# A fused attention and mixing block whose eight streams of steps are interleaved in a new order

## The chip, the cores and the metric

The kernel runs on all eight cores of one Trainium2 chip. All cores execute the same program on different parts of the tokens. The metric is device time in microseconds (us) of the slowest core.

Engine names: PE is TensorE's matmuls, PEld its weight loads, DVE is VectorE, ACT is ScalarE, POOL is GpSimd, SP is SyncE, which issues most copies. A matmul or transpose writes PSUM, eight banks of 512 columns in float32.

## The reference

Input is one sequence of 4096 tokens with 256 features. The output is the input plus causal self-attention of its layer norm, plus a channel mix of the layer norm of that:

```python
x = x + attn(layernorm(x), wq, wk, wv, wo)      # 16 heads of 16, causal, softmax in float32
x = x + ffn(layernorm(x), W_r, W_k, W_v, mu_r, mu_k)
# ffn: xr, xk mix each token with the one before it by mu_r, mu_k;
#      sigmoid(xr @ W_r) * (relu(xk @ W_k) ** 2 @ W_v)
```

The weights of queries and keys are scaled so that scores are large, and the softmax needs the true maximum of each row.

## The kernel before, in words

Each core computes the keys and values of all 4096 tokens for itself and the output of its own 512 or so queries (eight runs of 62 and a small one of 17, called mini). Nothing is exchanged between cores.

Work is cut into steps, and each step belongs to one of eight streams, whose steps have a fixed order (`make_streams`):

- `l`: loads on SP: weights (`w_load`), the eight chunks of 512 tokens (`x_load`, line 517), the queries' tokens (`xqp_load`, line 509), mask rows of the keys (`rows_load`, line 525).
- `k`: for each chunk of keys: statistics on DVE (`stats`, line 787), their power on POOL (`rstd`), scaling on POOL (`scale`, line 619), transposes on PE (`xturn`, line 1008), the projection (`project`, two steps, line 1022). The result is split in a high half (ACT, line 705) and a low half (DVE, line 855), and copied into the key tensor by DMA (`bands`, line 465; high halves on SP's queue, low ones on POOL's). For chunks 6 and 7 these copies are six separate steps (`band`).
- `q`: the same for the queries, with their own weights (`wturn`, line 988; `xturn`, line 1003; `project`, 1022; `project_mini`, 1032).
- `v`: 32 `value` steps (line 1041), each copied out by ACT.
- `m`: the row maxima. There are four ranges R of queries and four groups g of heads, 16 units. Each has up to 18 `max` steps: PE computes a bank of scores (line 1059, 972 for the causal part) from one half e of the rows of the array, and DVE reduces it (line 873, or 871 for the step "rest", which covers what is over behind whole chunks). Then `negmax` (DVE 880, POOL), `turn_max` (a transpose on PE, line 1071) and `m_load`, copies on SP (lines 554 and 557) that place the maxima as extra rows of the queries.
- `s`: `score` steps (line 1100): scores with the maximum already subtracted, then the exponential on ACT (line 730) into one of six buffers.
- `p`: `pv` steps (line 1134): probabilities times values into one PSUM bank, and `ctx_out`, which copies a unit's context out.
- `f`: the rest of each tile of tokens: `late_load` (seven copies, lines 543 to 546), `ctx_turn`, `back`, `attn`, `turn2`, `mix`, `up`, `gate`, `down` (lines 1150 to 1200), `out`.

`ORDER` is a string of 855 letters. `make_plan` reads it from left to right and takes the next step of the stream that the letter names. The resulting plan is one list, and each engine and each queue executes its part of every step in the order of this list. So the string sets the order on all engines at once, and which steps stand behind a waiting one. Any string with the same count of each letter computes the same result, if no step stands ahead of one that it needs.

The plan also sets the PSUM banks: ahead of the first score, TensorE steps take seven banks in turn; from then until the last context they take three, since four belong to the scores. A step waits until the engine that reads its bank has released the step three (or seven) before it. The score steps use two pairs of banks in turn, and wait for the exponential two scores back.

Of the kernel before, what the change touches and what calls it, by code (L numbers as in the profile page):

```python
# [189 lines left out]

ORDER = (
    "llllkkllkllklkqlkkllvkkkkqkklvqkklqkkqkkqkkkvkkqkkvkqkkqkvqqqqvvlvqkkkvlkkvvvkmmmmlkmlmkkkkkvmvmkvmv",
    "mmkmkmmmmkmkmmmvkkvvkkmmkmmvmmvkmmmmkmkkvfmkmmmkkmmmmmmmkkkvmmkmmvmmvvmmsvmssmvsmsmmpvpmsmmpmsmsvmkv",
    "kmmmlpsskmmfpmmsslmppmspmssmmpmmsppkmmskmmpsmsvmmmssmmppmmkmssmmpmmspvmssmmmpmmppvmmmmmsvmsmfsmmpffp",
    "msmsmmfsmmsmpfmmkfmmkfffpmkmsmmfmsmsmpmmvmsmsmpmpmfkmssmmmpmmsfmsvmssmmpmfkmmsfmmmsmmkpmfmssfmmpkmps",
    "mfsmfmpfvvsmsmffpsskmmppmmfmmfpmsmmplmsmmfffmsmsmmmvmmfsmsmmpmmsmpmmsmpsmsmmpmsmmfspmpmssmmpmfmmmsmm",
    "pmsmsmmsmmpmsmmpmssmmvmsmsmmpmmmsmpmmsvfpmmmmsmfpsmsmmpmfffsmsmpmmssmmpmmssmpmmsfmsmsmpmmfmmpmssmpmm",
    "smpmsmmfsmmmsmsmmpmsmmpmmsmpmsmmspmpmssmmpmmsvmsmsmmpmmsmsmpmssmmpmsfmmfmmmsmmpmmssmpmmsfmssmmpmmspm",
    "pmsmfpmmssmmpmsmsmpmsmsmmpmmsmpmsmmsffmmmmspsmmsmpmmsmsppmsmsmmpmmsmsmpmmsmssmmpmsmsmmpsfmsmmpmmsmpm",  # L200
    "mfffmsmsffsspspspfsspspsspfsfspsspspssffpppffffffffffff",
)

# [1095 lines left out]
```

How the kernel before makes its waits and increments, by code:

```python
        def wait_released(eng, step):  # L432
            eng.wait_ge(released_by[step[0]], number[step] + 1)
# [34 lines left out]
        def wait_bands(eng, which):  # L468
            part = part_of[which]
            eng.wait_ge(high_placed[part], 16 * 4)
            eng.wait_ge(low_placed[part], 16 * 2)
            eng.wait_ge(rows_placed[part], 16 * 2)
# [27 lines left out]
        @block.sync  # L501
        def _(sp):
            for step in plan:
                kind = step[0]
                if kind == "w_load":
                    name = step[1]
                    sp.dma_start(raw[name], a[name].rearrange("(k p) c -> p k c", p=P)).then_inc(raw_loaded[name], 16)
                elif kind == "xqp_load":
                    sp.dma_start(xqp, a["xqp"]).then_inc(xqp_loaded, 16)
                elif kind == "xq_load":
                    t = step[1]
                    sp.wait_ge(v_ready, FREED_CHUNKS * TB)
                    if number[step] >= 2:
                        sp.wait_ge(x2_ready, number[step] - 1)
                    sp.dma_start(xq[0:tokens_of(t), number[step] % 2], a["xq"][0:tokens_of(t), t]).then_inc(xq_loaded[t], 16)
# [12 lines left out]
                elif kind == "bands":  # L528
                    which = step[1]
                    sp.wait_ge(hi_ready, number["project", which, 1] + 1)
                    if which == "q":
                        sp.wait_ge(hi_mini_ready, 1)
                    for band in (0, 2) if which == "q" else (0, 1):
```

## Time and profile before

| | |
|---|---|
| times of three runs | 338.82, 342.79, 366.79 us (median 342.79) |
| the profiled execution | span 339.7 us on its slowest core, 334.8 to 339.7 over the cores; of its time only the span is recorded |
| PE busy | 308.0 us (91%) |
| DVE busy | 249.8 us (74%) |
| ACT busy | 215.5 us (63%) |
| POOL busy | 72.9 us (21%) |
| costliest groups | DVE 873 (row maxima) 181.0 us, ACT 730 (exponentials) 162.3, PE 1059 (scores for maxima) 86.4, PE 1134 (values) 86.1, PE 1100 (scores) 69.0 |

The busy shares are averages over stages with different limits. Until about 45 us keys and queries are prepared, until about 85 us maxima, projections and values are mixed, until about 303 us maxima, scores and value products are mixed, and the rest is the last unit and the last tile of tokens. Matmuls are pipelined and several run at once in different parts of the array, so PE can be busy and still have room.

### The profile page before, as it was taken

How to read it: one execution, taken by the hardware profiler on the slowest of the kernel's cores; microseconds unless marked ns; L12 is line 12 of the kernel's file. 1: busy time of each engine (PE TensorE's matmuls, PEld its weight loads, DVE VectorE, ACT ScalarE, POOL GpSimd, SP SyncE). 2: the span in 40 equal slices, each digit the busy share in tenths (PEclk: the TensorE clock that was granted, in tenths of full speed). 3: DMA queues.
4: the chain of work that ended last, by engine and by line, in shares of the span. 5: the costliest groups of instructions: out<-in, count | busy, mean ns of one | idle time of the engine just before them, and what ended most of it. 6: DMA issues, size and time to landing. Idle time of an engine off the chain costs nothing.

```text
span 339.7 us, 15506 instructions; the slowest of 8 cores (334.8 to 339.7 us)
## 1 busy us (share of the span) xinstructions
PE 308.0 (91%) x6776; PEld 212.1 (62%) x6776; DVE 249.8 (74%) x538; ACT 215.5 (63%) x317; POOL 72.9 (21%) x213
## 2 busy tenths in 40 slices
PE   8759999999999998999798999899998898878995
PEld 8335665556767764666556666566776666665773
DVE  2697289987757797889688798888998888960022
ACT  1324443436757684686566777788787787878932
POOL 5189345631312102021100101010102001010010
PEclk9979999999979999999999999999999999999999
DMA  6997799783140000014000000000000000000000
GB/s 172 265 207 182 116 136 199 110 174 64 50 77 18 4 7 17 2 34 88 17 4 19 5 5 4 2 5 4 19 4 17 7 2 4 4 5 13 8 4 15
DMA packets 10274, 17.76 MB, mean 52 GB/s; under 512 B 2410, under 2 KB 5434, under 8 KB 10186
## 3 DMA queue, kind: packets, MB, share of 16 engines
q1 hardware_dynamic: 9040, 14.23, 19.4%
q0 software_dynamic: 1024, 2.47, 4.3%
q8 instruction: 54, 0.88, 1.2%
q14 instruction: 12, 0.10, 0.1%
q10 hardware_dynamic: 144, 0.07, 0.1%
HBM read 9.02 MB, written 0.53 MB: 28 GB/s over the span
## 4 chain that ended last, share of the span: by engine, by line
PE 70%; DVE 10%; issue 7%; DMA 5%; ACT 5%; POOL 2%; SPq 1%; POOLq 0%; ACTq 0%; DVEq 0%
PE ctx_ps L1134 19%; PE banks L1059 14%; PE banks L1100 10%; PE banks L1041 9%; PE banks L1022 8%; DVE row_max L873 7%; DMA values<-core_x 4%; PE banks L1181 4%; ACT probs L730 4%; PE banks L1008 1%; PE banks L1200 1%; DVE bn L787 1%; PE banks L972 1%; POOL shared L619 1%; PE banks L1071 1%
## 5 line engine op out<-in xcount | busy, mean ns | idle before, releaser
L873 DVE TENSOR_REDUCE row_max<-banks 128x1 f32<-128x512 f32 x288 | 181.0, 683 | 28.1 <-PE banks L1059 20.4
L730 ACT ACTIVATE probs<-banks,pow_out 128x1008 f32<-128x1008 f32 (+3 forms) x164 | 162.3, 1034 | 36.4 <-PE banks L1100 34.2
L1134 PE MATMUL ctx_ps<-probs,values 128*32 128x126 f32 (+1 forms) x2656 | 86.1, 266 | 5.4 <-issue 4.9
L1059 PE MATMUL banks<-keys,queries 59*64 59x512 f16 (+3 forms) x704 | 86.4, 359 | 3.2 <-DVE shared L929 1.1
L1134 PEld LDWEIGHTS ctx_ps<-probs,values 128*32 128x32 f32 x2656 | 64.5, 110 | 22.8 <-issue 19.8
L1100 PE MATMUL banks<-queries,keys 59*64 59x126 f16 (+1 forms) x2656 | 69.0, 215 | 5.6 <-ACT probs L730 2.6
L1100 PEld LDWEIGHTS banks<-queries,keys 59*64 59x64 f16 x2656 | 52.5, 107 | 18.0 <-issue 11.5
L665 POOL TENSOR_SCALAR_AFFINE_SELECT probs<-probs 62x126 f32<-62x126 f32 x64 | 18.7, 293 | 146.8 <-ACT probs L730 146.3
L1059 PEld LDWEIGHTS banks<-keys,queries 59*64 59x64 f16 x704 | 28.2, 105 | 30.1 <-DVE row_max L873 14.9
L1041 PE MATMUL banks<-wvT,shared 128*128 128x256 f32 x128 | 33.4, 392 | 0.7 <-DVE row_max L873 0.6
L1022 PE MATMUL banks<-shared,wkT 128*128 128x512 f32 x64 | 30.9, 622 | 0.6 <-ACT shared L689 0.3
L1041 PEld LDWEIGHTS banks<-wvT,shared 128*128 128x128 f32 x128 | 22.5, 189 | 6.9 <-issue 4.4
L705 ACT CAST halves<-banks 128x512 f16<-128x512 f32 x16 | 9.4, 586 | 26.4 <-PE banks L1022 26.4
L699 ACT COPY values<-banks 128x256 f32<-128x256 f32 x32 | 11.9, 374 | 16.3 <-PE banks L1041 12.6
L1022 PEld LDWEIGHTS banks<-shared,wkT 128*128 128x128 f32 x64 | 12.0, 199 | 12.8 <-issue 12.5
L647 POOL TENSOR_SCALAR neg_max<-neg_max 128x4 f32<-128x4 f32 (+1 forms) x16 | 3.1, 196 | 71.4 <-DVE neg_max L880 71.4
L855 DVE TENSOR_TENSOR halves<-banks,halves 128x512 f16<-128x512 f32 x16 | 10.8, 685 | 9.4 <-ACT halves L705 9.4
L787 DVE BATCH_NORM_STATS2 bn<-values 128x6 f32<-128x256 f32 x32 | 11.2, 412 | 4.1 <-DMA values<-core_x 4.1
L619 POOL TENSOR_SCALAR values<-values,rstd 128x256 f32<-128x256 f32 x28 | 13.0, 482 | 0.7
L465 POOL DMA_DIRECT2D keys<-halves x16 | 8.8, 549 | 16.5 <-DVE halves L855 10.3
L606 POOL TENSOR_TENSOR rstd<-var_eps,half_minus 128x4 f32<-128x4 f32 (+1 forms) x10 | 9.9, 991 | 10.9 <-DVE var_eps L847 10.8
L1008 PE MATMUL banks<-eye,values 128*128 128x128 f32 x64 | 9.2, 279 | 3.2 <-POOL values L619 3.0
(122 smaller groups left out, 232.2 us busy)
## 6 DMA issues: line engine op xcount, KB each, us to landing
values<-core_x SPq DMA_DIRECT2D x8, 512.0 KB, 13.7
keys<-halves SPq DMA_DIRECT2D x32, 128.0 KB, 5.4
keys<-halves POOLq DMA_DIRECT2D x16, 128.0 KB, 4.9
keys<-core_key_rows SPq DMA_DIRECT2D x16, 88.0 KB
queries<-max_turned SPq DMA_DIRECT2D x64, 0.5 KB
shared<-core_xqp SPq DMA_DIRECT2D x1, 640.0 KB, 9.6
queries<-ctx_sb SPq DMA_DIRECT2D x4, 144.0 KB, 5.5
shared<-core_xq SPq DMA_DIRECT2D x4, 126.0 KB
```

What stands on the lines that cost most here:

```text
L619: last = nc.gpsimd.tensor_scalar(src[0:p], src[0:p], rstd[0:p, i:i + 1], 1.0, ALU.mult, ALU.mult)
L665: nc.gpsimd.affine_select(own, own, [[0, 2], [1, RC]], ALU.is_ge, 0.0, base=-1, channel_multiplier=-1)\
L730: nc.scalar.activation(probs[:, s % PSLOTS, :, 0:w], scores[:, 2 * (s % 2):2 * (s % 2) + 2, 0:w], ACT.Exp, scale=pow_out[:, 5:6]).then_inc ...
L787: last = nc.vector.bn_stats(bn[0:p, i], src)
L873: nc.vector.reduce_max(row_max[:, slot, e, n, c:c + 1], bank, AXX).then_inc(max_done, 1)
L1008: last = nc.tensor.transpose(bank[:, P * k:P * (k + 1)], x_in[:, which, k, P * c:P * (c + 1)], eye[:])
L1022: last = nc.tensor.matmul(bank, wT[name][:, c, P * oc:P * (oc + 1)], xqT[:, c, 0:QM] if which == "q" else xT[:, which, c], start=(c == 0), ...
L1041: last = nc.tensor.matmul(bank[:, 0:D], xT[:, j, c, P * k:P * (k + 1)], wT["wv"][:, c], start=(c == 0), stop=(c == NC - 1))
L1059: last = nc.tensor.matmul(bank[head_rows(x, 64), at:at + w], queries_of(g, x, e, slice(RS * r, RS * (r + 1))), keys_of(g, x, e, T * c, w), ...
L1100: last = nc.tensor.matmul(out[head_rows(half, 64), e, at:at + TQ - first], keys_of(g, h, e, P * kb + 64 * half, 64), by_run(queries_of(g, ...
L1134: last = nc.tensor.matmul(ctx_ps[32 * i:32 * i + 32, first:TQ], values[:, v0:v0 + 32], probs[:, slots[x], e, at:at + TQ - first], start=(k ...
L1181: last = nc.tensor.matmul(bank[0:p, 0:D], left[:, c, 0:p], late_w[right][:, c], start=(c == 0), stop=(c == NC - 1))
```

## The change

`ORDER` is replaced by another string with the same number of each letter. Nothing else differs: the same 855 steps with the same instructions, in other places. Its first and last lines:

```diff
 ORDER = (
-    "llllkkllkllklkqlkkllvkkkkqkklvqkklqkkqkkqkkkvkkqkkvkqkkqkvqqqqvvlvqkkkvlkkvvvkmmmmlkmlmkkkkkvmvmkvmv",
+    "klklqlkkklkkllvlkkkvlqqlqqkkqkkkklkkkkvklvkkkqlkqqlvvqqqvqqkkklkvvvkvkkvkkvkvkvmllmklmkmlmkmkvkkvkmmv",
...
-    "mfffmsmsffsspspspfsspspsspfsfspsspspssffpppffffffffffff",
+    "pffmffsspffssfppsspsspsfspsfspsspspsspssfpfppffffffffffff",
 )
```

The first place is SP's queue in the first 40 us. `keys<-halves` are the bands of keys, four copies for a chunk on this queue, `values<-core_x` is the load of a chunk, `queries<-ctx_sb` are the queries' bands. Before:

```order
L517 DMA values<-core_x 128x1024
L525 DMA keys<-core_key_rows 11x4x1024 x2
L517 DMA values<-core_x 128x1024
L525 DMA keys<-core_key_rows 11x4x1024 x2
L517 DMA values<-core_x 128x1024
L465 DMA keys<-halves 16x4x1024 x8
L525 DMA keys<-core_key_rows 11x4x1024 x2
L465 DMA queries<-ctx_sb 16x4x1152 x4
L465 DMA keys<-halves 16x4x1024 x4
```

and now:

```order
L517 DMA values<-core_x 128x1024
L465 DMA keys<-halves 16x4x1024 x4
L525 DMA keys<-core_key_rows 11x4x1024 x2
L517 DMA values<-core_x 128x1024
L465 DMA keys<-halves 16x4x1024 x4
L525 DMA keys<-core_key_rows 11x4x1024 x2
L465 DMA queries<-ctx_sb 16x4x1152 x4
L517 DMA values<-core_x 128x1024
L465 DMA keys<-halves 16x4x1024 x4
```

The three loads are those of chunks 3, 4 and 5. Chunk 4's load moved behind chunk 0's bands, chunk 5's behind the bands of chunks 0 and 1 and of the queries.

The second place is PE from the projection of chunk 1 on. Before:

```order
L1022 MATMUL banks<-shared,wkT 128x512 x4
L988 MATMUL banks<-eye,early 128x128 x4
L1008 MATMUL banks<-eye,values 128x128 x8
L1003 MATMUL banks<-eye,shared 128x128 x8
L1041 MATMUL banks<-wvT,shared 128x256 x2
L1013 MATMUL banks<-eye,shared 128x64 x2
L1022 MATMUL banks<-early,wqT 128x512 x4
L1032 MATMUL banks<-early,wqT 128x64 x4
L1041 MATMUL banks<-wvT,shared 128x256 x6
```

and now:

```order
L1022 MATMUL banks<-shared,wkT 128x512 x4
L988 MATMUL banks<-eye,early 128x128 x4
L1003 MATMUL banks<-eye,shared 128x128 x8
L1041 MATMUL banks<-wvT,shared 128x256 x4
L1013 MATMUL banks<-eye,shared 128x64 x2
L1022 MATMUL banks<-early,wqT 128x512 x4
L1041 MATMUL banks<-wvT,shared 128x256 x2
L1032 MATMUL banks<-early,wqT 128x64 x4
L1008 MATMUL banks<-eye,values 128x128 x8
```

The transposes of chunk 2 (line 1008) moved behind the queries' transposes (1003) and projections. On DVE and POOL the statistics and the scaling of the queries moved ahead of those of chunk 2 in the same way, and on DVE the scaling of wv stands right behind the statistics of wv, and the statistics of wq ahead of the scaling of wk. Between here and the first step "rest" of the maxima, 11 value steps now stand ahead of that step, and 8 before.

The third place is PE around the last maximum, the second of the two rows `64x16`. Before:

```order
L1100 MATMUL banks<-queries,keys 64x126 x16
L1059 MATMUL banks<-keys,queries 64x16 x2
L1134 MATMUL ctx_ps<-probs,values 32x126 x16
L1059 MATMUL banks<-keys,queries 64x16 x2
L1190 MATMUL banks<-eye,shared 128x126 x2
L1071 MATMUL banks<-eye_h,max_parts 8x128
L1100 MATMUL banks<-queries,keys 64x126 x4
L1100 MATMUL banks<-queries,keys 64x63 x12
L1100 MATMUL banks<-queries,keys 64x126 x4
L1100 MATMUL banks<-queries,keys 64x63 x12
L1200 MATMUL banks<-shared,late 128x126 x4
L1181 MATMUL banks<-late,shared 126x256 x2
```

and now:

```order
L1059 MATMUL banks<-keys,queries 64x16 x2
L1100 MATMUL banks<-queries,keys 64x126 x16
L1134 MATMUL ctx_ps<-probs,values 32x126 x16
L1071 MATMUL banks<-eye_h,max_parts 8x128
L1100 MATMUL banks<-queries,keys 64x126 x16
L1134 MATMUL ctx_ps<-probs,values 32x126 x16
L1190 MATMUL banks<-eye,shared 128x126 x2
L1100 MATMUL banks<-queries,keys 64x126 x4
L1100 MATMUL banks<-queries,keys 64x63 x12
L1100 MATMUL banks<-queries,keys 64x126 x4
L1100 MATMUL banks<-queries,keys 64x63 x12
L1134 MATMUL ctx_ps<-probs,values 32x126 x16
```

Two scores and two value products moved behind the last maximum, and one value product moved ahead of the two steps `up` (line 1200) and `gate` (line 1181), behind which the last unit's first scores stand in both.

Elsewhere in the plan, `late_load` moved from place 141 to 208, the six band steps of chunk 7 from places 326 to 419 to places 370 to 568, and its mask rows from 436 to 591; the first maximum that reads chunk 7 stands at place 599 before and 598 now. The statistics of chunk 5 stand behind the first two maxima on DVE, and stood ahead of them.

## Rows read from the trace of the kernel before

**Rows 1.** The page: span, and busy time of each engine.
```profile
span 339.7 us, 15506 instructions; the slowest of 8 cores (334.8 to 339.7 us)
...
PE 308.0 (91%) x6776; PEld 212.1 (62%) x6776; DVE 249.8 (74%) x538; ACT 215.5 (63%) x317; POOL 72.9 (21%) x213
```

**Rows 2.** Spans and granted clock: the core behind the slowest, core 4.
```profile
core 1: 336.8 us, clock 0.994
```

**Rows 3.** Busy time by windows, core 4: stretch, its length, engines, clock, DMA share.
```profile
45.00:85.00 40.00, 39.88 (x389) 23.63 (x391) 34.60 (x76) 17.72 (x39) 16.80 (x48) 1.00 0.79 136
85.00:140.00 55.00, 52.34 (x1308) 36.04 (x1302) 41.38 (x80) 36.93 (x62) 10.41 (x39) 0.97 0.12 27
140.00:200.00 60.00, 54.54 (x1455) 36.89 (x1451) 49.66 (x96) 42.25 (x57) 6.99 (x26) 1.00 0.10 24
200.00:303.00 103.00, 94.72 (x2792) 66.86 (x2788) 90.75 (x167) 80.79 (x96) 10.01 (x38) 1.00 0.03 6
```

The columns behind the length are PE, PEld, DVE, ACT and POOL, each busy us with its instructions, then the granted clock, the DMA share and GB/s.

**Rows 4.** Timeline of PE: start, us, what, and idle before it with its releaser.
```profile
20.17 1.09 PE L1008 MATMUL banks<-eye,values 128*128 128x128 f32 x8 [2.97 <-POOL values L619]
21.70 1.08 PE L988 MATMUL banks<-eye,early 128*128 128x128 f32 x4 [0.44 <-issue]
...
29.30 1.09 PE L1003 MATMUL banks<-eye,shared 128*128 128x128 f32 x8 [0.67 <-POOL shared L619]
```

**Rows 5.** DMA issues in windows at 11.6, 44.6, 45.2 us: size, us to landing.
```profile
values<-core_x SPq DMA_DIRECT2D x1, 512.0 KB, 19.2
...
keys<-halves SPq DMA_DIRECT2D x1, 128.0 KB, 6.7
...
values<-core_x SPq DMA_DIRECT2D x1, 512.0 KB, 7.8
```

**Rows 6.** Timeline of SP: issue of chunk 5's load, of the queries' bands.
```profile
11.64 0.53 SPq L517 DMA_DIRECT2D values<-core_x  x1
...
36.38 2.63 SPq L465 DMA_DIRECT2D queries<-ctx_sb  x4
```

**Rows 7.** Windows around the queries' bands, columns as in rows 3.
```profile
34.00:38.00 4.00, 4.00 (x21) 3.15 (x20) 1.58 (x3) 1.88 (x6) 2.81 (x6) 1.00 0.34 83
38.00:58.00 20.00, 19.95 (x139) 12.16 (x139) 14.30 (x37) 7.88 (x18) 9.57 (x22) 1.00 1.03 164
```

**Rows 8.** Timeline of DVE: the statistics of wq, and of chunk 6.
```profile
11.51 0.75 DVE L787 BATCH_NORM_STATS2 bn<-early 128x6 f32<-128x256 f32 x2
...
53.03 1.40 DVE L787 BATCH_NORM_STATS2 bn<-values 128x6 f32<-128x256 f32 x4
```

**Rows 9.** Timeline of PE: the first maxima "rest", and two value steps.
```profile
51.34 0.39 PE L1059 MATMUL banks<-keys,queries 59*64 59x128 f16 x12
...
52.16 1.89 PE L1041 MATMUL banks<-wvT,shared 128*128 128x256 f32 x8
```

**Rows 10.** Windows of the tail, columns as in rows 3.
```profile
302.00:308.00 6.00, 3.52 (x69) 2.65 (x69) 1.57 (x6) 3.86 (x10) 1.14 (x5) 1.00 0.02 4
308.00:324.60 16.60, 15.78 (x532) 11.87 (x524) 1.51 (x5) 15.38 (x17) 0.61 (x3) 1.00 0.04 12
```

**Rows 11.** Timeline of the tail: PE's two waits, an exponential, a score, a value product.
```profile
303.40 0.22 PE L1071 MATMUL banks<-eye_h,max_parts 128*8 128x128 f16 x1 [0.85 <-POOL max_parts L654]
...
307.78 0.64 PE L1100 MATMUL banks<-queries,keys 59*64 59x126 f16 x32 [1.49 <-DMA queries<-max_turned]
308.25 1.10 ACT L730 ACTIVATE probs<-banks,pow_out 128x1008 f32<-128x1008 f32 x1 [1.53 <-PE banks L1100]
...
309.50 0.42 PE L1100 MATMUL banks<-queries,keys 59*64 59x126 f16 x16
...
314.24 1.07 PE L1134 MATMUL ctx_ps<-probs,values 128*32 128x126 f32 x32
```

**Rows 12.** Windows of the two stretches at half clock on core 4.
```profile
21.46:24.87 3.41, 3.17 (x7) 1.92 (x8) 3.34 (x15) 1.06 (x2) 3.16 (x6) 0.50 1.07 195
96.60:100.00 3.40, 3.27 (x60) 2.01 (x60) 1.81 (x3) 1.67 (x2) 0.58 (x2) 0.51 0.51 76
```

More of the change, by code:

```diff
@@ L192 @@
 ORDER = (
-    "llllkkllkllklkqlkkllvkkkkqkklvqkklqkkqkkqkkkvkkqkkvkqkkqkvqqqqvvlvqkkkvlkkvvvkmmmmlkmlmkkkkkvmvmkvmv",
[L194 to L200, printed above, removed]
-    "mfffmsmsffsspspspfsspspsspfsfspsspspssffpppffffffffffff",
+    "klklqlkkklkkllvlkkkvlqqlqqkkqkkkklkkkkvklvkkkqlkqqlvvqqqvqqkklkvvvkvkkvkkvkvkvmllmklmkmlmkmkvkkvkmmv",
+    "mkvkkkvmmmmmmmmkkmmmkvkvvklkmmmvmkmkmmmmvmmkkkkmmmkmmmmmmmmkkvmmmmlmvmmsvvmsmsmmkmssmkkppmsmmppmkmms",
+    "skvmmmssfmmppmsmmsppmmsfvsmmsmkppmssmmpmmmpskvmmmsmkmssmmppsmmvmsmsmmpmpmssmpmmmsfpmmsmmmpfmfsmmspmm",
+    "psfmmssmvpmmvsmmffkmmkffppfmsmmmfsmmfmsmmpmpsmsmfmmsvmsmmvmsmmsmpfmmsmkpmmpmfmmmmfmsmmpmssmmfpfmmsfv",
+    "msmmpmsmmfsmpmsmvmsmsmpmfpfmmsffmmmssmmfpmfsmvmsmkmpmmsmpmsmmsmpmmsmpmfskmmfmfssmmppmmmpmmsvsmmfmssm",
+    "mpmksmmsmpmsmmsmpmmsmpmmsmsmpmmsvmmfmmmssmmpmmpkssmmpmsmmspfmsmmpfffksmpmsmmsmpmmssmpmmsfmmlpsmsmpmm",
+    "mpmsmfmmmmssmmpmmsmpmmssmfsmmsmfpmssmmpmmpssmmpsmmvmsmmsmpmmsmpmmssmmpfmmmsmsmmpmmssmpmsmmsmsmpmmssm",
+    "pmfpmsmmsmpmmsmpmmsmsmpmmssmpmmspmfmmmmsmsmpmsmmpmsmmsmsfmsmmppmssmmpmsmmpmmssmpmmsmsmpmsmmmsmmfspms",
+    "pffmffsspffssfppsspsspsfspsfspsspsspssfpfppffffffffffff",
 )
```

## The prediction, written before the changed kernel ran

> **What bounds the kernel now.** I read the page's head and its busy shares first: span 339.7 us, TensorE (PE) 91% busy on the slowest core [rows 1]. Then the cores: core 4 is the slowest, the next one ends at 336.8 [rows 2]. Then the stages, in a table of windows [rows 3]. From 45 to 85 us PE is busy 39.88 of 40 us and VectorE (DVE) 34.60: both nearly full, PE the bound. From 85 to 303 us PE is busy 201.6 of 218 us and DVE 181.8 (the three rows added). Neither is full. Maxima go through three PSUM banks that PE fills and DVE empties, so each waits for the other, and a new interleaving can only change how often. After 303 us no maxima are left, and ScalarE (ACT) and PE share the tail: 15.38 and 15.78 us busy of 16.6 in its dense part [rows 10].
>
> **The change.** No instruction is added or removed; only positions differ. The two orders agree in their statistics: maxima that stand next to one of the other row half form 107 pairs in both, and between the first score and the last context the runs of maxima without other TensorE work in them have lengths 1, 2, 3 in 101, 83, 5 cases before and 97, 87, 4 now. So I cost four places.
>
> *1. The queries' normalization moves ahead of chunk 2's.* PE waits twice in the start: 0.44 us ahead of the turning of wv, 0.67 us ahead of the queries' turning [rows 4]. Now wv is scaled right behind its statistics, and POOL scales the queries before chunk 2, so both waits should go: -1.1 us. In exchange the statistics of wq stand ahead of the scaling of wk: 0.75 us on DVE for the two largest of their five instructions, about 1.2 in all [rows 8]; that delays the first projection, but PE afterwards stands idle for 2.97 us ahead of chunk 1 [rows 4], which waits for a load and not for this, so it costs nothing. If that cover were gone it would cost 1.2. Bounds: -1.1 to 0.
>
> *2. The loads of chunks 4 and 5 move behind band copies on SP.* Chunk 5's load was issued at 11.64 us and landed 19.2 us later, at 30.8 [rows 5, 6]. Now it stands behind the queries' band copies, which wait for the queries' projection (36.38 to 39.01 us, [rows 6]), so it goes out near 39. From 34 to 38 us the DMA engines are 0.34 busy; from 38 to 58 us they are full (1.03, 164 GB/s) [rows 7]. A load of 512 KB (524,288 bytes) at 164 GB/s is 3.2 us, moved from a time with room into one without. Everything behind it on the queue lands 3.2 us later. Chunk 4's load goes out near 21, behind chunk 0's bands, and has until 38; DVE now takes it behind the queries' low parts, so it costs nothing.
> The last band of chunk 2 was issued at 44.6 us and landed 6.7 us later, at 51.3 [rows 5]; the first remainder maximum, which reads it, starts at 51.34 [rows 9]. It becomes 54.5. PE reaches that maximum later too, since 11 value steps stand ahead of it and not 8: three at 0.95 (1.89 for two, [rows 9]) is 2.8 us, less the 1.1 of place 1, so 53.0. PE waits 1.5 us. Chunk 6's load landed at 53.0 (45.24 and 7.8, [rows 5]), and DVE began its statistics at 53.03 [rows 8]. It becomes 56.2, or 57.3 with two row copies of 88 KB (1.1 us at the same rate) that now also stand ahead of it. Measured against progress (1.7 us later by the extra value steps and the lead) DVE is late by 1.5 to 2.6 us; behind it in its queue stand the six maxima of the second group, and PE needs their banks. The waits of PE and DVE overlap, so I take +2.0 for both. Lower bound 0, if the load slips through; upper bound 3.2 + 1.1 = +4.3, if DVE's delay passes whole to PE. DVE has 5.4 us of idle time in 45 to 85 to absorb some, so the middle is nearer.
> The late weights' seven copies leave SP ahead of chunk 5's bands, which frees its queue, but nobody in the trace waits for those bands: 0. The last copies of chunk 7 stand closer to their first reader, but still 30 steps ahead: 0, or up to 1 if POOL is late.
>
> *3. The middle, 85 to 303 us.* The same work is interleaved anew. The bounds are the stages of this trace: PE idle is 2.66 of 55 us (4.8%) in the best and 5.46 of 60 (9.1%) in the worst [rows 3]. Now it is 16.4 us in all. The best rate over all 218 us would give 10.5, the worst 19.8: -5.9 to +3.4. Since the counts above agree, I take 0.
>
> *4. The tail.* Behind the last maximum, at about 302 us, PE waits 0.85 us for its transposed parts and 1.49 us for their copies into the queries [rows 11]; from 302 to 308 us PE is idle 2.48 and ACT 2.14 of 6 us [rows 10]. Now two more scores (0.42 each) and two more value products (1.07 each), 3.0 us of PE with two exponentials of 1.10 [rows 11], stand behind the last maximum, and the value product of block 6 moves ahead of the final unit's first scores. The hole is filled. The gain is the hole, 2.5 us, if PE sets the pace before the last maximum, and nothing if DVE does; in 200 to 303 us they are busy 92% and 88%, so half: -1.3, bounds -2.5 to 0.
>
> **Sum**: -1.1 + 2.0 + 0 - 1.3 = -0.4 us, so the profiled span of 339.7 would be 339.3. Of the three times, 366.79 stands far off; the other two, 338.82 and 342.79, have 340.8 between them, 0.6% under the median shown, and the profiled span lies between them. Forecast: 340.4 us, no change that can be told. 2%, about what a measurement of this kernel can tell from none, is 6.8 us.
>
> **A rule against place 2.** The rows show SP's copies landing in the order of their issue: the band of 44.6 at 51.3, the load of 45.24 at 53.0 [rows 5]. The Trainium skill, "DMA: Bandwidth & Descriptors", section "Queues, rings and completion order", says that an engine takes turns between queues packet by packet, and that completion is not first in, first out per issuing engine. 
> - *The middle interlocks better* (the order makes DVE and PE wait as in the best stage): -5.9 with -1.1, +2.0 and -2.5, that is -7.5, 333.3 us. For it: from the 400th step on, the new order is three to five maxima ahead, relieving DVE later. Against: the equal counts. 12%.
> - *Slower: DVE's lateness never heals.* At 53 to 57 us DVE waits for chunk 6 and PE for chunk 2's band. The lateness of 4.3 us passes whole to PE and the 1.5 us wait adds to it; an idle PE loses its clock, as after the idle 2.97 us ahead of 20.17 [rows 4], when 0.50 was granted (1.2 of 2.4 GHz) for 3.41 us [rows 12], at most 1.7 us of work. With DVE late and setting the pace, the middle runs at its worst rate (+3.4) and the tail gains nothing. With the lead of 1.1 that is +9.8, 350.6 us. It decides from 6.8 us, so the middle must lose 0.4 or more besides. For it: PE and DVE both near full there [rows 3]. Against: DVE's 5.4 us. 11%.
>
> The forecast's own mechanism has 57%. The range takes in the forecast with the bounds of its costs (0 + 4.3 + 3.4 above, -1.1 - 5.9 - 2.5 below), cut at each end where one in ten is left out: 334 to 347. Core 4 also carried a second half-rate stretch, 96.6 to 100 us [rows 12], that is up to 1.7 of the 2.9 us by which it is the slowest [rows 2]; whether the new slowest core has one is chance and lies within the range. Faster 0.12, within 2% 0.57 + 0.20 = 0.77, slower 0.11.
>
> **What would show it.** Place 1: no PE wait ahead of the wv turning or the queries', which would start near 27.5 us. Place 2: chunk 5's load issued near 39 us and landing at 48 or later; the first remainder maximum waiting for a band until about 54.5; DVE waiting for chunk 6 until 56 to 57. If the bands land by 52, the first rival holds. Place 3: PE busy in the middle within 1% of 92.5%. Place 4: no wait for the max copies ahead of the final unit's scores, ACT without a hole there. I am wrong if a wait of over 2 us appears in the middle for a band of chunk 6 or 7, or for POOL's masks, of which nothing in this trace warns.

## The result and the profile after

The changed kernel takes 338.83 us in the median of 20 runs, against 340.64 us in the median of 20 runs of the kernel before. The forecast was 340.4 us, with a range of 334 to 347. In some executions of every kernel the cores of one die or of both end some 15 us later, at a granted clock near 0.91, so ratios are taken from the executions without that, and in the last group of experiments, where most had it, from the undisturbed executions and cores. The ratio is 0.9925, with a 95% interval of 0.9898 to 0.9952: a small gain, and by the 2% of the forecast no change.

The head of the page after answers to [rows 1]:

```profile
span 335.7 us, 15505 instructions; the slowest of 8 cores (327.9 to 335.7 us)
...
PE 307.7 (92%) x6776; PEld 217.0 (65%) x6776; DVE 246.7 (73%) x538; ACT 216.1 (64%) x317; POOL 72.6 (22%) x213
```

The instructions are the same in number, and the busy times of all engines within 2.3% of those before. But the cores now lie 7.8 us apart, and 4.9 before. The busy time by windows on the slowest core, core 0 (columns as in rows 3), against core 4 before in rows 3, shows one stage that became worse and others that became better:

```profile
34.00:38.00 4.00, 4.00 (x18) 2.97 (x17) 1.77 (x9) 1.95 (x5) 3.21 (x7) 1.00 1.08 146
38.00:58.00 20.00, 15.10 (x86) 9.32 (x85) 8.50 (x20) 5.87 (x12) 5.11 (x11) 0.91 1.04 149
45.00:85.00 40.00, 34.35 (x247) 19.82 (x248) 30.27 (x72) 12.12 (x27) 15.71 (x43) 0.96 0.82 130
85.00:140.00 55.00, 51.25 (x1375) 36.59 (x1373) 42.21 (x83) 39.69 (x64) 10.49 (x40) 1.00 0.17 43
140.00:200.00 60.00, 57.43 (x1432) 40.09 (x1434) 52.61 (x102) 42.69 (x61) 6.43 (x26) 1.00 0.06 17
200.00:299.00 99.00, 95.56 (x2817) 68.60 (x2812) 89.68 (x166) 80.15 (x94) 10.24 (x38) 1.00 0.04 12
299.00:303.00 4.00, 4.00 (x121) 3.25 (x122) 1.62 (x5) 3.45 (x9) 1.12 (x3) 1.00 0.02 5
303.00:323.00 20.00, 18.30 (x563) 13.77 (x562) 1.75 (x6) 17.99 (x24) 1.75 (x6) 1.00 0.04 10
```

From 45 to 85 us PE was 39.88 of 40 us busy [rows 3], and now 34.35. From 85 to 303 us it was 201.6 of 218, and now 208.2, that is 95.5% and not 92.5%. From 34 to 38 us, when the queries' bands are issued, the DMA share was 0.34 [rows 7], and now 1.08.

The hole of the start stands in the timeline of PE on core 0, ahead of the very first maximum (start, us, what, and idle before it with its releaser):

```profile
42.62 1.03 PE L1041 MATMUL banks<-wvT,shared 128*128 128x256 f32 x4
48.21 0.42 PE L1059 MATMUL banks<-keys,queries 59*64 59x512 f16 x4 [4.56 <-DMA queries<-ctx_sb]
...
56.91 0.39 PE L1059 MATMUL banks<-keys,queries 59*64 59x128 f16 x12 [0.34 <-DMA keys<-halves]
```

PE has nothing to do for 4.56 us until the queries' bands land. The first maximum "rest" (56.91) then waits only 0.34 us for its band. The timeline of SP on the same core, where chunk 4's and chunk 5's loads are the two rows `values<-core_x`:

```profile
19.92 2.60 SPq L465 DMA_DIRECT2D keys<-halves  x4
22.56 0.94 SPq L525 DMA_DIRECT2D keys<-core_key_rows  x2
23.54 0.35 SPq L517 DMA_DIRECT2D values<-core_x  x1
25.29 2.48 SPq L465 DMA_DIRECT2D keys<-halves  x4
...
33.67 3.30 SPq L465 DMA_DIRECT2D queries<-ctx_sb  x4
37.01 0.59 SPq L517 DMA_DIRECT2D values<-core_x  x1
```

The queries' bands are issued earlier than before (33.67, and 36.38 in rows 6), so their lateness is all in flight. Their row among the DMA issues, of the page before and of the page after (size, median us from issue to landing):

```profile
queries<-ctx_sb SPq DMA_DIRECT2D x4, 144.0 KB, 5.5
```

```profile
queries<-ctx_sb SPq DMA_DIRECT2D x4, 144.0 KB, 9.8
```

The DMA engines did not only get more to do in that time, they had also been left without work earlier. This is the stretch from 18 to 22 us, first of core 4 before, then of core 0 now (columns as in rows 3):

```profile
18.00:22.00 4.00, 1.40 (x10) 1.19 (x11) 3.35 (x16) 1.07 (x2) 3.52 (x7) 0.93 1.04 235
```

```profile
18.00:22.00 4.00, 3.61 (x18) 2.15 (x18) 3.86 (x21) 2.23 (x5) 2.96 (x5) 1.00 0.29 100
```

The loads of chunks 4 and 5 were in flight here before; chunk 5's landed at 30.8 us [rows 5]. Now chunk 4's load stands on SP's queue behind chunk 0's bands, and these go out only from 19.92 us on. The DMA share is 0.29 here, and from 22 to 34 us it is 1.07.

**Where the time went.** For each core and kernel I took from the trace when PE had done a given amount of its work, each step weighed with the time that it takes on PE. The difference to the kernel before at the same amount, mean over the cores, in us (negative: ahead):

| kernel | 44 us | 82 us (first score) | 112 us | 255 us | 280 us | end |
|---|---|---|---|---|---|---|
| changed | -2.4 | +3.6 | +5.1 | -1.4 | -1.4 | -4.2 |

So the changed kernel loses 7.5 us from 44 to 112 us, wins 6.5 from 112 to 255, and 2.8 behind 280. Each kernel has one profiled execution here. Kernels with the same steps up to a point differ there by up to 2.9 us (at 112 us; at 82 us by 0.3 in the old order and by 1.4 in the new one), so differences of 1 to 2 us in such a table need a second witness.

### The profile page after: what moved, and what is told of

It reads as the page before. It is cut to its first block, busy times and chain, and to the rows that moved or that the text cites. A ratio compares the mean times of both kernels' runs of the same rounds, so it can differ in the third digit from the quotient of the medians.

```text
span 335.7 us, 15505 instructions; the slowest of 8 cores (327.9 to 335.7 us)
## 1 busy us (share of the span) xinstructions
PE 307.7 (92%) x6776; PEld 217.0 (65%) x6776; DVE 246.7 (73%) x538; ACT 216.1 (64%) x317; POOL 72.6 (22%) x213
## 4 chain that ended last, share of the span: by engine, by line
PE 68%; DVE 13%; issue 6%; DMA 6%; ACT 4%; SPq 1%; POOL 0%; POOLq 0%; ACTq 0%; DVEq 0%
PE ctx_ps L1134 19%; PE banks L1059 14%; PE banks L1100 10%; DVE row_max L873 8%; PE banks L1022 8%; DMA values<-core_x 6%; PE banks L1041 6%; PE banks L1181 4%; ACT probs L730 3%; PE banks L1008 2%; PE banks L1200 2%; DVE bn L787 1%; SPq L465 1%; PE banks L972 1%; PE banks L988 1%
## 5 line engine op out<-in xcount | busy, mean ns | idle before, releaser
L1059 PE MATMUL banks<-keys,queries 59*64 59x512 f16 (+3 forms) x704 | 87.7, 360 | 7.8 <-DMA queries<-ctx_sb 4.6
L1134 PE MATMUL ctx_ps<-probs,values 128*32 128x126 f32 (+1 forms) x2656 | 82.8, 264 | 1.6 <-ACT probs L730 1.4
L1100 PE MATMUL banks<-queries,keys 59*64 59x126 f16 (+1 forms) x2656 | 71.8, 215 | 3.7 <-ACT probs L730 1.6
L1134 PEld LDWEIGHTS ctx_ps<-probs,values 128*32 128x32 f32 x2656 | 63.0, 109 | 17.5 <-issue 14.6
L1100 PEld LDWEIGHTS banks<-queries,keys 59*64 59x64 f16 x2656 | 55.0, 106 | 13.5 <-issue 10.3
L1059 PEld LDWEIGHTS banks<-keys,queries 59*64 59x64 f16 x704 | 29.3, 104 | 34.5 <-DVE row_max L873 14.7
L665 POOL TENSOR_SCALAR_AFFINE_SELECT probs<-probs 62x126 f32<-62x126 f32 x64 | 18.7, 292 | 130.6 <-ACT probs L730 130.6
L1022 PE MATMUL banks<-shared,wkT 128*128 128x512 f32 x64 | 31.8, 632 | 2.1 <-DVE row_max L873 0.9
L1022 PEld LDWEIGHTS banks<-shared,wkT 128*128 128x128 f32 x64 | 11.9, 198 | 14.6 <-issue 14.4
L888 DVE RECIPROCAL recip<-banks 126x16 f32<-126x16 f32 (+3 forms) x7 | 1.6, 226 | 16.8 <-PE banks L1150 16.8
L972 PE MATMUL banks<-eye_big,tri 62*64 62x62 f16 (+1 forms) x144 | 11.7, 189 | 0.0
```

The source lines that it names most:

```text
L665: nc.gpsimd.affine_select(own, own, [[0, 2], [1, RC]], ALU.is_ge, 0.0, base=-1, channel_multiplier=-1)\
L972: return nc.tensor.matmul(dst, left, right, start=False, stop=True, tile_position=tile_position)
L1022: last = nc.tensor.matmul(bank, wT[name][:, c, P * oc:P * (oc + 1)], xqT[:, c, 0:QM] if which == "q" else xT[:, which, c], start=(c == 0), ...
L1059: last = nc.tensor.matmul(bank[head_rows(x, 64), at:at + w], queries_of(g, x, e, slice(RS * r, RS * (r + 1))), keys_of(g, x, e, T * c, w), ...
L1100: last = nc.tensor.matmul(out[head_rows(half, 64), e, at:at + TQ - first], keys_of(g, h, e, P * kb + 64 * half, 64), by_run(queries_of(g, ...
L1134: last = nc.tensor.matmul(ctx_ps[32 * i:32 * i + 32, first:TQ], values[:, v0:v0 + 32], probs[:, slots[x], e, at:at + TQ - first], start=(k ...
```

## The experiments

All edits are other strings of the same letters. In the first two groups their times stand against 340.85 us (e1 to e4) and 339.59 us (e5 to e8) for the kernel before in the same group. The progress of all of them, as in the table above, is in one table at the end of the section.

**e1: old start, new rest.** The old order up to the first score, then the new one without the steps already done.

```diff
 ORDER = (
-    (the new string)
+    (the old string up to its first "s", then what is left of the new one in its order)
 )
```

> The old order up to the first score, all steps that are left in the new order. Theory A (two effects of opposite sign: in the new start the queries' bands land late, since the loads of chunks 4 and 5 and the bands of chunks 0 and 1 pile up ahead of them, about +5 us; in the new middle PE and DVE wait for each other less, about -8 us): this kernel has the gain without the loss, 0.975 to 0.982 of before, PE idle about 10 us in the middle, no wait over 1 us for the queries' bands. Rival B (the new start's lead of 1 us and the new tail make the 0.75%, the middle is even): 0.993 to 1.0.

Measured: 335.72 us, ratio 0.9847 [0.9771, 0.9923]. The gain is a little smaller than Theory A's (0.975 to 0.982) and clearly larger than Rival B's (0.993 to 1.0). The gain of the new order lies behind the first score, and is larger than the change shows.

**e2: new start, old rest.** The same with the strings exchanged.

> The new order up to the first score, all steps that are left in the old order. Theory A: the loss without the gain, 1.010 to 1.018 of before. Rival B: 0.995 to 1.0.

Measured: 351.69 us, ratio 1.0336 [1.03, 1.0372], nearly twice the loss that Theory A gave. The loss lies in the start, but about half of it is the cut's and not the new start's. In this string four old steps, `late_load`, two `k` and one `m`, stand ahead of the first score, and the changed kernel has them behind it. Up to these the two kernels have the same steps, and e2 is there 5.6 us behind the kernel before, the changed one 3.1 (at 76 us). Behind them it is 11.4 us behind (at 84 us), the changed one 3.9. On all eight cores of e2 PE waited 2.00 us right ahead of the first score, where the changed kernel has no wait, and beside that wait a stretch of 6.8 us at half clock began. This is core 4:

```profile
84.74 0.42 PE L1100 MATMUL banks<-queries,keys 59*64 59x126 f16 x16 [2.00 <-issue]
```

Which of these four steps makes PE wait was not tested. The clean measure of the new start is e12 below. Already before the cut chunk 6's load landed later than in the changed kernel (on core 4 at 56.6 and 54.4 us), and DVE waited 4.22 us for it and PE 2.90 us for DVE; why the same loads landed later in this run stays open.

**e3: new order, the two loads early.** Only the loads of chunks 4 and 5 and the row copies between them go back ahead of the first bands; PE, DVE, ACT and POOL do the same as in the changed kernel.

```diff
-    "klklqlkkklkkllvlkkkvlqqlqqkkqkkkklkkkkvklvkkkqlkqqlvvqqqvqqkklkvvvkvkkvkkvkvkvmllmklmkmlmkmkvkkvkmmv",
+    "klklqlkkklkkllvlkkkvlqqlqqkkqkkkklllllkkkkvkvkkkqkqqvvqqqvqqkkkvvvkvkkvkkvkvkvmllmklmkmlmkmkvkkvkmmv",
```

> The new order, but the loads of chunks 4 and 5 and the mask rows of chunks 1 and 2 ahead of chunk 0's bands on SP, as before. Theory A: the queries' bands land by 42 us on every core, PE's wait for them (4.56 us on core 0) is gone or under 0.5, and the time is 0.975 to 0.985 of before. Rival C (the bands are late because they are issued 3 us earlier on this core into a DMA that is full anyway; the loads only change places): the wait stays at 3 us or more and the time is that of the changed kernel, 0.99 to 0.995.

Measured: 335.22 us, ratio 0.9862 [0.9807, 0.9916], just outside Theory A's 0.975 to 0.985. It beats both kernels. The timeline of PE on its core 0, at the first maximum:

```profile
43.05 1.03 PE L1041 MATMUL banks<-wvT,shared 128*128 128x256 f32 x4
44.01 0.42 PE L1059 MATMUL banks<-keys,queries 59*64 59x512 f16 x4
```

No core waits there, and the bands took 5.8 us in the median, though they landed at 41.7 to 45.2 us and not by 42 on every core. At the first score the kernel is level with the one before, 3.6 us ahead of the changed one.

**e4: old order, the two loads late.** The reverse edit in the old string.

```diff
-    "llllkkllkllklkqlkkllvkkkkqkklvqkklqkkqkkqkkkvkkqkkvkqkkqkvqqqqvvlvqkkkvlkkvvvkmmmmlkmlmkkkkkvmvmkvmv",
+    "llllkkllkllklkqlkkvkkkkqkkvqkkqkkllqkkqkkkvkkqklkvkqkkqkvqqqqvvvqlkkklvlkkvvvkmmmmlkmlmkkkkkvmvmkvmv",
```

> The old order, with those two loads and the mask rows of chunks 1 to 3 at their new places on SP. Theory A: the queries' bands land at 46 us or later, the time is 1.008 to 1.015 of before. Rival C: 0.998 to 1.003.

Measured: 344.84 us, ratio 1.0144 [1.0071, 1.0218]. The two positions alone cost 4 us, as Theory A said, but not by its way: here the queries' bands were not late (landed by 43.0 to 45.4 us, before by 43.3 to 45.5). The loss came behind them, as these rows of DVE and PE on core 1 show: DVE waits for a late chunk with the maxima behind it, and PE for DVE.

```profile
47.59 1.41 DVE L787 BATCH_NORM_STATS2 bn<-values 128x6 f32<-128x256 f32 x4 [4.51 <-DMA values<-core_x]
...
50.36 3.37 PE L1022 MATMUL banks<-shared,wkT 128*128 128x512 f32 x4 [2.01 <-DVE row_max L873]
```

**e8: new order, only chunk 4's load early.** With it go the mask rows of chunk 1. It tells the two loads apart.

```diff
-    "klklqlkkklkkllvlkkkvlqqlqqkkqkkkklkkkkvklvkkkqlkqqlvvqqqvqqkklkvvvkvkkvkkvkvkvmllmklmkmlmkmkvkkvkmmv",
+    "klklqlkkklkkllvlkkkvlqqlqqkkqkkkklllkkkkvkvkkkqkqqlvvqqqvqqkklkvvvkvkkvkkvkvkvmllmklmkmlmkmkvkkvkmmv",
```

> The new order with chunk 4's load alone (and the mask rows of chunk 1) ahead of chunk 0's bands; chunk 5's load stays behind the queries' bands. If chunk 4's load is what holds up the queries' bands (it was costed at nothing): they land by 43 us on all cores, as in the run with both loads early, and PE does not wait for them; the wait for chunk 5 on DVE stays (2 us); 0.985 to 0.990 of before. If the two loads or chunk 5's are needed for it: bands as late as in the changed kernel, 46 us or later on some cores, 0.991 to 0.995.

Measured: 336.53 us, ratio 0.9896 [0.9863, 0.9928]. From the first maximum to the first score it takes 34.8 to 38.4 us, as the changed kernel (35.9 to 38.1) and not as e3 (34.9 to 35.0): that part belongs to chunk 5's load. Up to the first maximum it takes 42.6 to 46.3 us, like e3 (43.0 to 46.5) and not like the changed kernel (42.5 to 48.9): that part belongs to chunk 4's. In the changed kernel PE waits there 2.10 to 4.56 us for the queries' bands on five of eight cores, in e8 and e3 on none, though in e8 too the bands landed only at 41.9 to 46.3 us and not by 43 everywhere. At the first score the changed kernel is 1.1 us behind e8 and e8 2.5 us behind e3: chunk 4's load costs about 1.1 us and chunk 5's about 2.5.

**e5, e6, e7: pieces of the rest in an otherwise old order.** e5 takes the old order for 430 steps (to about 165 us) and the new one behind; e6 only the later places of chunk 7's six band copies; e7 the new order from the last unit's first maximum (about 275 us) on.

```diff
-    (the old string)
+    (e5: its first 430 steps, then what is left of the new string in its order)
+    (e6: the old string with the six "k" of chunk 7's copies at the new string's places)
+    (e7: the old string up to the last unit's first maximum, then what is left of the new one)
```

> The old order up to place 430 (about 170 us), all steps that are left in the new order. The gain of the middle came in three parts on the undisturbed cores: about 2 us before 160 us, 5 us from there to 225 us, and 3.5 us around the last maximum. If they are local and add up, this kernel has the last two, some 6 to 8 us: 0.977 to 0.985 of before. If the gain of 150 to 225 us comes from DVE having been given its maxima earlier, ahead of place 430 (the new order is three to five maxima ahead there), that part is missing: 0.987 to 0.993.

> The old order, with the six band steps of chunk 7 at the places they have in the new one (370 to 568 and not 326 to 419). Theory M (POOL waits in them for DVE's maxima, 5.5 us at 158, and the masks of the probabilities stand behind, so the value products come late): the waits of the value products in 150 to 200 us, 2.0 us, go, and the time is 0.988 to 0.994 of before. Theory D (the maxima's places make the gain, not the bands'): 0.998 to 1.002.

> The old order up to the first maximum of the last unit (place 740), all steps that are left in the new order. The tail's part alone: the hole ahead of the last unit's first scores (PE waits 0.85 and 1.49 us) is filled. By the prediction's term -1.3 us (0 to -2.5): 0.993 to 1.0. By the traces of both, which differ by 3.5 us there: 0.988 to 0.992.

Measured: e5 339.44 us, ratio 0.9981 [0.9953, 1.0009]; e6 342.08, 1.0069 [1.004, 1.0097]; e7 339.26, 0.9997 [0.9963, 1.003]. e5 meets neither of its two expectations. e6 does away with the thought that waits of POOL for chunk 7's copies made the old middle slow: it gains nothing. The time is that of one core, the slowest, and hides small gains. The mean of the eight cores of an execution shows them: 336.2 us for the kernel before (335.5 to 336.7 in 20 executions), 334.5 for e5 (332.8 to 335.2 in 8; the profiled one is the fastest) and 334.8 for e7 (334.4 to 335.3 in 10). So e7 gains 1.4 us, which is also what its trace ends ahead, and e5 1.7. e5 has steps out of place at its cut: all its cores have a stretch of 3.4 to 10.2 us at half clock between 166 and 181 us, and it falls back from +0.3 at 148 us to +2.1 at 180, before the new order behind the cut takes it to -0.9 at 218.

**e9 to e12: clean cuts.** e1, e2, e5 and e7 have steps out of place at the cut. But at steps 276 and 678 (about 111 and 255 us) both strings have done exactly the same steps, so there pieces can be exchanged without any. e11 has one step out of place at each of its cuts, 372 and 570 (148 and 218 us).

```diff
-    (the old string)
+    (e9: old 1 to 276, new from 277)
+    (e10: old 1 to 276, new 277 to 678, old from 679)
+    (e11: old 1 to 372, new 373 to 570, old from 571)
+    (e12: new 1 to 276, old from 277)
```

> The first 276 steps in the old order (to about 111 us), all behind them in the new one. Both orders have done exactly the same steps there, so nothing is out of place at the cut. Measured at equal TensorE work, the changed kernel is 5.5 us behind the old one at this point and 3.4 ahead at the end, so it gains 8.9 behind it. Theory L (the gain belongs to the order of the steps behind the cut): -8.9 us against the kernel before, about 331.7, ratio 0.974, and no half-rate stretch near 111 us. Rival C (part of the gain is only that a late kernel catches up: VectorE had more time to get ahead): the gain is that of the changed kernel at most, -3.4 us, ratio 0.990, with a slower middle than in the changed kernel.

> The old order, with only steps 276 to 678 (about 111 to 255 us) in the new one; at both ends the two orders have done the same steps. Theory L: the difference of that stretch alone, from +5.5 to -0.9 us, is -6.4 us, about 334.2, ratio 0.981. Rival C: 0 to -1, ratio 0.997 to 1.0, since there is no lateness to be caught up.

> The old order, with only steps 372 to 570 (about 148 to 218 us) in the new one (two steps are out of place at the cuts). In this stretch the new order puts the preparation of chunk 7 later and maxima earlier. The changed kernel goes from +4.1 to -0.9 us there. Theory L: -5.0 us, about 335.6, ratio 0.985, and nearly nothing left for the rest of steps 276 to 678 (-1.4). Rival D (the gain needs the whole stretch; it comes from many small places): less than -2.5 us, ratio above 0.993. Rival C: 0.

> The first 276 steps in the new order, all behind them in the old one; the same steps are done at the cut. An earlier kernel with the new order only up to the first score lost 10.7 us, twice what the changed kernel was behind there, and the loss grew behind the cut, where steps were out of place. Theory L: the loss is that at 111 us, +5.5 us, about 346, ratio 1.016, so the other 5 us of the earlier kernel came from its cut. Rival G (a late start makes the old middle slower too): +8 to +11 us, ratio 1.024 to 1.032. Rival C: the lateness is partly caught up, +2 us or less, ratio 1.006 or less.

Measured, in single undisturbed executions: e10 336.94, e11 339.85, e12 347.55 us, against 342.38, 342.59 and 343.35 for the kernel before. That is -5.4 to -6.4 us for e10 (Theory L: -6.4), -2.5 to -3.5 for e11 (between L with -5.0 and D), and +4.2 to +5.2 for e12 (L: +5.5; G and C fall). There is no interval for them, and e9 has no such execution. But the span of every core of every execution is known. This is the mean over the undisturbed cores (granted clock over 0.95) of this group:

| kernel | cores | mean span, us | against before | Theory L |
|---|---|---|---|---|
| before | 40 | 338.6 | | |
| e9 | 24 | 330.7 | -7.9 | -8.9 |
| e10 | 30 | 334.2 | -4.4 | -6.4 |
| e11 | 24 | 335.7 | -2.9 | -5.0 |
| e12 | 32 | 343.7 | +5.1 | +5.5 |

Rival C, that a late kernel only catches up, gave -3.4 at most for e9 and 0 to -1 for e10, and falls.

The progress of each kernel against the kernel before (e9 and e11: their four undisturbed cores):

| kernel | 44 us | 82 us | 112 us | 255 us | 280 us | end |
|---|---|---|---|---|---|---|
| e1 | +0.2 | +1.2 | +4.4 | -1.4 | -1.2 | -4.0 |
| e2 | -1.6 | +10.5 | +11.4 | +9.7 | +9.9 | +10.2 |
| e3 | -1.9 | 0.0 | +1.9 | -3.8 | -3.2 | -5.8 |
| e4 | 0.0 | +3.3 | +4.9 | +3.1 | +3.3 | +3.9 |
| e5 | 0.0 | 0.0 | +0.3 | -0.5 | -0.5 | -3.4 |
| e6 | +0.2 | +0.3 | +2.4 | +0.5 | +0.6 | +0.3 |
| e7 | -0.1 | +0.3 | +0.5 | 0.0 | +0.9 | -1.4 |
| e8 | -1.8 | +2.5 | +4.3 | -2.2 | -2.0 | -4.7 |
| e9 | +0.3 | +0.3 | +2.9 | -2.5 | -2.7 | -5.4 |
| e10 | +0.3 | +0.3 | +2.1 | -3.3 | -3.0 | -2.5 |
| e11 | 0.0 | +0.2 | +2.5 | -1.5 | -1.2 | -0.9 |
| e12 | -1.0 | +5.0 | +7.4 | +5.9 | +6.2 | +6.6 |

Read by columns, it is the main result. From 112 to 255 us every kernel with the new order there gains 5.4 to 6.5 us, whether it comes to 112 us late (changed kernel, 6.5; e1, 5.8; e8, 6.5) or nearly in time (e3, 5.7; e9, 5.4; e10, 5.4). The gain belongs to the order of those steps, and is not lateness that heals. But not all of it is the order's: the kernels with the old order there (e2, e4, e6, e7, e12) gain 0.5 to 1.9 too. The profiled execution of the kernel before was a poor one in this stretch, with a half-rate stretch between 161 and 172 us on five of its cores, worth 1.1 us in the mean. Between the mean of the six kernels with the new order (5.9) and that of the six with the old one (1.2, with the kernel before as 0) lie 4.7 us, and e10 agrees with its -4.4. e11, with the new order for half of the stretch, gains 4.0, or 2.8 more than the old ones; its cores say 2.9.

PE's idle time says the same. Its holes above 0.15 us between the same two amounts of work (112 and 255 us) sum up, in the mean over the cores, to 7.2 to 8.4 us in the six kernels with the old order, 2.8 to 3.4 in the six with the new one, and 5.6 in e11.

Behind 280 us the new order gives 2.6 to 2.9 where it also orders the maxima before, and e7, where it does not, 2.3 with 0.9 of it lost first.

e6, e9, e10 and e11 also lose 1.8 to 2.6 us from 82 to 112 us, where their steps are those of the kernel before. That is no effect of an edit; the last section returns to it. The kernels with the new order in this stretch lose 1.5 to 2.4 us (e1, with its cut, 3.2), e3, with both loads early, 1.9. On all eight cores of the changed kernel PE waits 1.1 to 2.2 us for an exponential ahead of a value product between 93 and 102 us, where the kernel before, up to 112 us, has no wait for an exponential over 0.3 us. This row is of core 4:

```profile
94.56 1.49 PE L1134 MATMUL ctx_ps<-probs,values 128*32 128x126 f32 x40 [2.19 <-ACT probs L730]
```

## Why the prediction was right, and where it was not

The time, 338.8 us, lies 1.6 under the forecast, and "no change that can be told" by the 2% was right. That was in part luck: it came out as the sum of steps that missed, with opposite signs.

**Place 1** (-1.1 forecast). Both waits that it speaks of are gone: in the timeline of PE on core 0 the turning of wv and that of the queries follow without idle time, where rows 4 had 0.44 and 0.67 us.

```profile
19.11 1.04 PE L1008 MATMUL banks<-eye,values 128*128 128x128 f32 x8
19.98 0.60 PE L988 MATMUL banks<-eye,early 128*128 128x128 f32 x4
20.97 3.67 PE L1022 MATMUL banks<-shared,wkT 128*128 128x512 f32 x8 [0.39 <-issue]
24.48 0.60 PE L988 MATMUL banks<-eye,early 128*128 128x128 f32 x4
24.92 1.04 PE L1003 MATMUL banks<-eye,shared 128*128 128x128 f32 x8
```

At 44 us the new order is 1.8 to 2.4 us ahead where the bands are in time or nearly (changed kernel, e3, e8), so the term was too small by about 1, and the bound of -1.1 did not hold. It was read from core 4 alone, and on five other cores of the kernel before PE had waited 1.40 us, not 0.67, for the queries' turning. The cost of the statistics of wq was taken out of the wait ahead of chunk 1, as the step said: core 0 now waits 2.62 us ahead of the turning of wk and 0.77 ahead of the first projection, and none ahead of chunk 1, where it had waited 2.71.

**Place 2** (+2.0 forecast, bounds 0 to +4.3) **was right for one load and missed the other.** The failing sentence is that chunk 4's load, going out near 21 us with time until 38, "costs nothing". It has time, but what is behind it has not. It was issued at 23.54 and landed at 30.8; the DMA, left at 0.29 from 18 to 22 us, was full from then on to 38 us and beyond, and the queries' bands landed at 48.1 us on core 0, so that PE waited 4.56 us, at a place where the prediction took the bands as unchanged. e8 shows this by taking only that load, with its mask rows, away. It takes the new order around it: in e4, with both loads late in the old order, the bands were in time. Chunk 5's load did what the step says: issued at 37.01, landed at 52.1, chunk 6 and the first maximum "rest" late behind it. On cores 1, 4 and 6, whose queries' bands were in time, the "rest" waits 0.2 to 1.2 us for its band (forecast 1.5). On core 0 DVE began chunk 6 at 61.1 us, not at 56 to 57, as both delays meet there:

```profile
52.10 1.41 DVE L787 BATCH_NORM_STATS2 bn<-values 128x6 f32<-128x256 f32 x4 [2.13 <-DMA values<-core_x]
...
61.11 1.08 DVE L787 BATCH_NORM_STATS2 bn<-values 128x6 f32<-128x256 f32 x3 [2.26 <-DMA values<-core_x]
```

The two positions cost 3.6 us at the first score in the new order (changed kernel against e3), still 3.2 at 112 us (+5.1 and +1.9), and 3.3 in the old order (e4): inside the bounds, but 1.6 to 1.8 times the term. By e8 about 2.5 of it is chunk 5's load, for which +2.0 stood, and 1.1 chunk 4's, for which 0 stood. Of the rest of the +6.0 between 44 and 82 us, 1.9 is there in e3 too, and is what the new order itself gives back. The first rival (the load does not hold up the bands) falls.

The prediction argued it by the order of landing on SP's queue, and read too much from two rows there. The copies of that queue do not land in the order of their issue: before, on core 4, chunk 5's load was issued at 11.64 us and landed at 30.8 [rows 5, 6], while the first of chunk 0's bands was issued behind it, at 17.85, and landed 7.7 us later, near 25.6; now, on core 6, chunk 4's load was issued at 21.95 and took 9.0 us, and chunk 1's first band, issued at 25.09, took 4.5 and landed ahead of it, near 29.6. That agrees with the Trainium skill ("DMA: Bandwidth & Descriptors", section "Queues, rings and completion order"), by which completion is not first in, first out per issuing engine. A load can hold up the copies behind it all the same: on core 0 chunk 4's load had landed before the queries' bands were issued, so what held these up (9.8 us in the median, and not 5.5) was not the load itself but a DMA that stayed full.

**Place 3** (0 forecast, bounds -5.9 to +3.4) **missed.** The failing step is "since the counts above agree, I take 0". Counts of runs of maxima do not say how often PE waits. Measured: -6.5 us from 112 to 255 us against the profiled execution of before, and about -4.7 against all kernels with the old order there, inside the bound of -5.9 that the best stage gave. The second rival (the middle interlocks better, 12%) was true in its mechanism. What it consists of can be read from PE's waits, 85 to 303 us, of core 0 before (for what it waited: us in all, times, longest):

```profile
PE ctx_ps L1134 <- issue: 4.3, 8, 1.2
PE banks L1100 <- ACT probs L730: 2.4, 6, 0.5
PE banks L1071 <- POOL max_parts L654: 1.7, 3, 0.8
PE banks L1059 <- DVE shared L929: 1.1, 2, 0.6
PE banks L1100 <- issue: 0.8, 2, 0.7
```

and of core 0 after:

```profile
PE banks L1100 <- issue: 1.5, 2, 1.1
PE ctx_ps L1134 <- ACT probs L730: 1.4, 1, 1.4
PE banks L972 <- issue: 1.2, 1, 1.2
PE banks L1059 <- issue: 1.0, 2, 0.6
PE banks L1059 <- DVE row_max L873: 0.8, 4, 0.3
```

The largest sums of before are gone or small: the waits of the scores for the exponential two scores back, for POOL's part of the maxima, for DVE's mixing of a tile (L929), and most of the "issue" of the value products. No wait is the cause by itself: the longest has 1.2 us, and e11 shows that half of the steps from 276 to 678 carry about 3 us of the gain. Summed over all holes of PE above 0.15 us, mean over the cores, 85 to 303 us: 13.4 us before and 7.4 after; 12.5 to 14.6 in e2, e4, e6, e7 and e12, and 7.0 to 8.6 in e1, e3, e8 and e9. Which single places of steps 373 to 570 do it was not tested.

**Place 4** (-1.3 forecast). The hole ahead of the last unit's scores is gone, as the step said. This is PE's timeline on core 0 there, where rows 11 had waits of 0.85 and 1.49 us:

```profile
297.74 1.07 PE L1134 MATMUL ctx_ps<-probs,values 128*32 128x126 f32 x32
298.97 0.22 PE L1071 MATMUL banks<-eye_h,max_parts 128*8 128x128 f16 x1 [0.16 <-POOL max_parts L654]
299.12 0.42 PE L1100 MATMUL banks<-queries,keys 59*64 59x126 f16 x16
299.46 1.07 PE L1134 MATMUL ctx_ps<-probs,values 128*32 128x126 f32 x32
...
304.21 0.64 PE L1100 MATMUL banks<-queries,keys 59*64 59x126 f16 x32
```

e7, the new tail alone, gains 1.4 us in the mean of its cores, in ten executions as in the trace, which is the term; its time (-0.3 us, with an interval of about 1 us to each side) is too coarse for that. With the new order of the maxima before it, the gain is 2.8 us in the changed kernel, past the bound of -2.5.

**The slower rival** (DVE's lateness never heals, +9.8) had the right beginning: PE idle and then at half clock. On core 0 a stretch of 3.4 us at half clock began at 48.9 us, right behind the 4.56 us wait; cores 0 and 2, the slowest with 335.7 and 335.5 us, were the two with such a stretch there. It fell because the middle no longer ran at the old rate. e12, the new start with the old middle, is what it describes, and even it lost 4 to 5 us and not 9.8.

**The sum.** Forecast: -1.1 + 2.0 + 0 - 1.3 = -0.4. Measured by progress: -2.4 up to 44 us, +7.5 to 112, -6.5 to 255, 0 to 280, -2.8 to the end, together -4.2; the slowest cores of the two profiled executions differ by 4.0 (339.7 and 335.7), and the medians of the times by 1.8. The profiled execution of the changed kernel, with a time of 337.5 us, is the second fastest of its 20, so the profiles flatter it. The forecast was as near as it was because a loss and a gain, each larger than their terms, stood against each other.

## What to carry to other kernels

A load that is moved back "because it has time" must be costed for what it is then ahead of: read how full the DMA is when the copies behind it fly, who waits for those first, and whether the DMA runs dry while the load waits for its turn. Counting patterns in an order (how long the runs of one kind of step are) says nothing of its waits; where PE is 92% busy in a stage in which no engine is full, the idle 8% is what an order can win, and the bound of the best stage (-5.9 us here, with -4.7 measured) belongs in the forecast as more than a remote case. And a change of a whole order can be taken apart: look for places where both orders have done the same steps, and exchange the pieces there; a cut elsewhere brings waits of its own, as in e2 and e5. Here e3 beats both kernels, and the old order up to step 276 with the new one behind it (e9) is by its progress as far ahead. A time that is the slowest of eight cores hides gains of 1 to 2 us that the mean of the cores shows.
